# A decoder layer with a scan loop: attention steps moved to other units, value sums on TensorE, four pairs of moments on ScalarE

### What is the reference?

```python
# x: (4, 256, 256); ctx: (4, 256, 128)
qkv = einsum('lne,fe->lnf', x, weight_qkv)        # 16 heads of 16; attention is over l (4 positions), causal
attn = softmax(where(causal, einsum('lnhd,mnhd->nhlm', q * SCALE, k), -inf))
x = layernorm(x + einsum('lne,fe->lnf', einsum('nhlm,mnhd->lnhd', attn, v), weight_out))

# the second sublayer: a state-space scan over ctx, with x as the gate z
u = silu(conv1d(in_proj_w @ ctx) + conv_b);  dt, B, C = split(x_proj_w @ u)
delta = softplus(dt_proj_w @ dt + dt_proj_b);  A = -exp(A_log)          # 16 states
state = state * exp(delta * A) + (delta * u) * B;  y = sum_n state * C + D * u
x = layernorm(x + y * silu(x))

# the third: gate, up and down with weights rounded to -1, 0, 1 and activations to 8 bits
x = layernorm(x + qlinear(silu(qlinear(x, w_gate)) * qlinear(x, w_up), w_down))
```

### What was edited?

The queries, keys and values of tiles 2 to 5 are made in units 0 to 3 through `p_y`, so that the first state sums come one unit later; only tiles 6 and 7 stay in units 13 to 17. Query position 2 moves from units 16 to 25 to units 8 to 18. GpSimd forms the products of shares and values, and no longer adds them: TensorE adds over m in PSUM, in matmuls with the identity that also turn the result. Mean and variance of pairs 2 and 3 of the first norm and 0 and 1 of the second are formed by ScalarE sums (`stats` there, `root_act` on GpSimd). At the start, eight matmuls on ones are run first, ScalarE's table loads and copies have another order, and the two Softplus of the second half become two biased copies and one Softplus. In the third sublayer several steps have another order, and the last tile is rounded, turned and multiplied in halves.

```diff
...
+VSLOT = (0, 0, 2, 0)
...
-        prod = sb("prod", [P, 4, 2 * E])
-        o_sb = sb("o_sb", [P, 2, 2 * E])
+        prod = sb("prod", [P, 6, 2 * E])
...
-            for c in range(2):
-                sp.dma_start(ctx_sb[:, cols(c)], ctxt[:, cols(c)]).then_inc((s_ctx0, s_ctx1)[c], 16)
+            sp.dma_start(ctx_sb[:, cols(0)], ctxt[:, cols(0)]).then_inc(s_ctx0, 16)
             sp.dma_start(par_sb[:], par).then_inc(s_par, 16)
+            sp.dma_start(ctx_sb[:, cols(1)], ctxt[:, cols(1)]).then_inc(s_ctx1, 16)
...
+            pe.wait_ge(s_const, 1)
+            for k in range(8):
+                pe.matmul(p_t[:, cols(1)][:, 0:P], ones[:], ones[:], start=True, stop=True)
...
+            def key_value(t, dst):
+                qkv_piece(t, dst, E, 3 * E).then_inc(s_qkv, 1)
...
+            def qkv_tile(t):
+                qkv_piece(t, p_y[:, 0:BANK], 0, BANK)
+                qkv_piece(t, p_y[:, BANK:3 * E], BANK, 3 * E).then_inc(s_qkv, 1)
...
-                    pe.wait_ge(s_soft, 2)
+                    pe.wait_ge(s_qkv_sb, 6)
...
+            def turn_values():
                 for tt in range(2):
                     for e in range(2):
-                        src = (qkv[:, tt, 2 * E + e * P:2 * E + (e + 1) * P] if l == 0 else
-                               o_sb[:, l % 2, tt * E + e * P:tt * E + (e + 1) * P])
-                        mm = pe.transpose(p_x[:, e * 2 * P + tt * P:e * 2 * P + (tt + 1) * P], src, ident[:])
+                        mm = pe.transpose(p_x[:, e * 2 * P + tt * P:e * 2 * P + (tt + 1) * P],
+                                          qkv[:, tt, 2 * E + e * P:2 * E + (e + 1) * P], ident[:])
+                mm.then_inc(s_ot, 1)
...
+            def turn_o(l):
+                pe.wait_ge(s_pv, l)
+                for tt in range(2):
+                    for e in range(2):
+                        for m in range(l + 1):
+                            mm = pe.matmul(p_x[:, e * 2 * P + tt * P:e * 2 * P + (tt + 1) * P],
+                                           prod[:, VSLOT[l] + m, tt * E + e * P:tt * E + (e + 1) * P], ident[:],
+                                           start=(m == 0), stop=(m == l))
...
+                if j == 4:
+                    sum_state(0)
+                if j >= 4:
...
-                    query_key(3)
+                    pe.wait_ge(s_soft, 2)
+                    qkv_tile(2)
                 if j == 1:
-                    value(3)
+                    pe.wait_ge(s_qkv_sb, 3)
+                    qkv_tile(3)
                 if j == 2:
-                    pe.wait_ge(s_qkp_sb, 2)
-                    turn_o(0)
+                    pe.wait_ge(s_qkv_sb, 4)
+                    pe.wait_ge(s_xt1, 16)
+                    qkv_tile(4)
                 if j == 3:
+                    pe.wait_ge(s_qkv_sb, 5)
+                    qkv_tile(5)
+                    turn_values()
+                if j == 4:
...
+                    pe.wait_ge(s_ddiag, 1)
+                    d_u(0)
...
+                    query_key(6)
...
+                    pe.wait_ge(s_qkp_sb, 4)
+                    turn_o(2)
+                if j == 18:
+                    out_proj(2)
...
-                if j == 24:
+                if j == 26:
                     pe.wait_ge(s_x2, 2)
-                    turn_o(2)
-                if j == 25:
-                    out_proj(2)
-                if j == 28:
-                    pe.wait_ge(s_res1, 3)
+                    turn_o(3)
+                if j == 27:
+                    out_proj(3)
...
+            def turn_last(q):
+                pe.wait_ge(s_hq_dve, q + 1)
+                dst = p_t[:, cols(1 - q)].bitcast(BF16)
+                for j in range(4 * q, 4 * q + 4):
+                    mm = pe.transpose(dst[:, j * P:(j + 1) * P], hq[:, 1, j * P:(j + 1) * P], ident_bf[:])
+                mm.then_inc(s_hqtp, 1)
...
-            pe.wait_ge(s_res1, 4)
+            pe.wait_ge(s_xqt, 1)
             pe.wait_ge(s_dbu, UNITS)
             gate_mm(0)
             sum_state(UNITS - 3)
             pe.wait_ge(s_scan, UNITS - 1)
             up_mm(0)
+            pe.wait_ge(s_gate, 1)
+            gate_mm(1)
             sum_state(UNITS - 2)
             sum_state(UNITS - 1)
-            gate_up(1)
+            pe.wait_ge(s_hid, 1)
+            up_mm(1)
...
+            def biased(h):
+                act.wait_ge(s_dt, 3 + h)
+                act.activation(delta[:, h, cols(1)], p_x, ACT.Identity, bias=par_sb[:, h, DC + 1:DC + 2]).then_inc(s_dt_sb, 1)
...
+            tap(0, 0)
+            tap(1, 0)
+            link(act.activation(a_neg[:], par_sb[:, :, DC + 3:], ACT.Exp))
+            link(act.activation(a_neg[:], a_neg[:], ACT.Copy, scale=-1.0))
+            tap(0, 1)
+            tap(1, 1)
+            link(act.activation(spare[:, 0:1], mhalf[:, 0:1], ACT.Silu))
...
             act.activation(u[:, :, cols(0)], conv[:, :, cols(0)], ACT.Silu).then_inc(s_u, 1)
-            link(act.activation(a_neg[:], par_sb[:, :, DC + 3:], ACT.Exp))
-            link(act.activation(a_neg[:], a_neg[:], ACT.Copy, scale=-1.0))
-            dt_out(0, p_b[:, 2 * BANK:3 * BANK])
-            bc_out(0, p_b[:, 2 * BANK:3 * BANK])
+            act.activation(spare[:, 1:2], mhalf[:, 0:1], ACT.Softplus)
+            key_value_out(0, p_t[:, cols(1)])
+            dt_out(0, p_t[:, cols(0)])
+            high_out(0, p_t[:, cols(0)])
...
+            def stats(a, p, n):
+
+                if n > 1:
+                    act.wait_ge(s_ssq, 2 * (n - 1))
+                for t in range(2 * p, 2 * p + 2):
+                    act.activation(junk[:, t % 2, :], a[:, t, :], ACT.Copy, accum_out=tsum[:, t:t + 1]).then_inc(s_tsum, 1)
+                act.wait_ge(s_tsum, 2 * n)
+                act.activation(nmean[:, pair(p)], tsum[:, pair(p)], ACT.Copy, scale=-1.0 / E).then_inc(s_nmean, 1)
+                act.wait_ge(s_nmean, n)
+                for t in range(2 * p, 2 * p + 2):
+                    ins = act.activation(junk[:, t % 2, :], a[:, t, :], ACT.Square, bias=nmean[:, t:t + 1],
+                                         accum_out=ssq[:, t:t + 1])
+                    ins.then_inc(s_ssq, 1)
...
-            qkv_out(2)
+            act.wait_ge(s_split, 1)
+            rows_out(0, p_t[:, cols(0)])
...
+            key_value_out(1, p_x)
...
+                    qkv_out(2)
+                    act.wait_ge(s_conv, 12)
+                    act.activation(u[:, :, cols(1)], conv[:, :, cols(1)], ACT.Silu).then_inc(s_u, 1)
+                    qkv_out(3)
...
+                    qkv_out(4)
+                if i == 4:
+                    qkv_out(5)
...
+                if i in (8, 9):
+                    biased(i - 8)
                 if i == 10:
+                    act.wait_ge(s_dt_sb, 2)
+                    act.activation(delta[:, :, cols(1)], delta[:, :, cols(1)], ACT.Softplus).then_inc(s_soft, 1)
...
-                    probs(2)
+                    act.wait_ge(s_res1, 3)
+                    stats(x1, 2, 1)
+                if i == 22:
+                    act.wait_ge(s_x2, 1)
+                    stats(x2, 0, 2)
+                    standardise1(2)
+                if i == 23:
+                    act.wait_ge(s_x2, 2)
+                    stats(x2, 1, 3)
+                    probs(3)
...
+                if i == 30:
+                    act.wait_ge(s_res1, 4)
+                    stats(x1, 3, 4)
+                if i == 31:
                     x_out(0, p_x)
-                if i == 30:
-                    o_out(3)
+                    standardise1(3)
...
+            def root_act(n, lo, k, to, signal):
+
+                some = slice(lo, lo + k)
+                pool.wait_ge(s_ssq, 2 * n)
+                link(pool.tensor_scalar(vv[:, some], ssq[:, some], 1.0 / E, LN_EPS, ALU.mult, ALU.add))
+                link(pool.tensor_tensor(rstd[:, some], vv[:, some], mhalf[:, 0:k], ALU.pow))
+                pool.tensor_tensor(to[:, some], nmean[:, some], rstd[:, some], ALU.mult).then_inc(signal, 1)
...
-                if i == 6:
+                if i == 7:
                     shares(1)
-                    link(weighted(flat(0, 2), 1, 0, 2))
-                if i == 7:
-                    pool.tensor_tensor(o_sb[:, 1, :], prod[:, 0, :], prod[:, 1, :], ALU.add).then_inc(s_pv, 1)
-                if i == 10:
-                    pool.wait_ge(s_soft, 4)
+                    weighted(flat(VSLOT[1], 2), 1, 0, 2).then_inc(s_pv, 1)
+                if i == 8:
+                    pool.wait_ge(s_qkv_sb, 6)
+                    query_keys(2, 0, 2, 2)
+                if i == 9:
+                    query_keys(2, 2, 1, 4)
+                if i == 11:
+                    pool.wait_ge(s_soft, 3)
                     pool.tensor_tensor(du[:, :, cols(1)], delta[:, :, cols(1)], u[:, :, cols(1)],
                                        ALU.mult).then_inc(s_du1, 1)
+                    centre(2)
...
-                if i in (13, 14, 15):
-                    weight_clip(i - 13)
...
```

(134 more changed lines are left out.)

266 lines of the change are left out of this document (114 added, 152 removed).

### Where does the old version spend its time?

The page is one execution under the profiler, slowest core; times in us unless marked ns, Lnnn a source line. Parts: engine busy times, 40 slices in busy tenths (PEclk is TensorE's granted clock), DMA queues, the critical chain, the costliest instruction groups (busy, mean ns, idle before and its releaser), DMA issues.

```text
span 218.4 us, 1870 instructions
## 1 busy us (share of the span) xinstructions
PE 157.2 (72%) x524; PEld 75.6 (35%) x524; DVE 180.6 (83%) x223; ACT 142.2 (65%) x188; POOL 144.2 (66%) x138
## 2 busy tenths in 40 slices
PE   1989559997896999579539349527699737698560
PEld 0324333332453434225214035203354414355250
DVE  0797799999999999889999949984575997649994
ACT  6579992979993999997222345455415477756860
POOL 6000169568949789999799995799854244227762
PEclk9999966999999999889996959985799995879998
DMA  6999431213123112222211211111000000000102
GB/s 168 315 432 385 148 96 48 98 48 99 56 59 86 48 56 81 56 48 70 77 48 48 48 48 48 48 48 50 0 0 0 3 0 0 0 2 27 48 24 96
DMA packets 7977, 16.70 MB, mean 76 GB/s; under 512 B 1016, under 2 KB 2304, under 8 KB 7456
## 3 DMA queue, kind: packets, MB, share of 16 engines
q1 hardware_dynamic: 7968, 16.59, 22.7%
HBM read 15.47 MB, written 1.11 MB: 76 GB/s over the span
## 4 chain that ended last, share of the span: by engine, by line
DVE 41%; POOL 16%; PE 15%; issue 14%; ACT 11%; DMA 1%; POOLq 0%; DVEq 0%; SPq 0%; ACTq 0%
DVE state L1014 17%; DVE p_b L1006 5%; PE p_y L309 5%; POOL cs L823 5%; DVE hmax L1161 3%; DVE cs L1156 3%; ACT wraw L606 3%; ACT decay L585 2%; DVE delta L981 2%; POOL prod L800 2%; POOL wraw L830 2%; PE p_b L363 2%; DVE bn L1037 2%; PE p_y L466 2%; PE p_g L331 2%
## 5 line engine op out<-in xcount | busy, mean ns | idle before, releaser
L823 POOL TENSOR_TENSOR cs<-state,c_ring 128x1024 f32<-128x1024 f32 (+1 forms) x32 | 74.9, 2339 | 41.7 <-DMA c_ring<-bc_dram 21.5
L1014 DVE TENSOR_TENSOR_SCAN state<-decay,p_b 128x1024 f32<-128x1024 f32 x32 | 72.9, 2279 | 1.7 <-ACT decay L585 1.7
L309 PE MATMUL p_y<-cs,ident 128*128 128x512 f32 x128 | 68.4, 662 | 1.7 <-DVE y L1064 1.7
L585 ACT ACTIVATE decay<-delta,a_neg 128x510 f32<-128x510 f32 x64 | 42.4, 710 | 15.0 <-DVE state L1014 14.9
L1006 DVE TENSOR_TENSOR p_b<-du,p_g 128x1024 f32<-128x1024 f32 x32 | 39.1, 1223 | 11.4 <-PE p_g L290 10.0
L309 PEld LDWEIGHTS p_y<-cs,ident 128*128 128x128 f32 x128 | 27.5, 215 | 25.1 <-issue 20.1
L290 PE MATMUL p_g<-bc,sel 96*128 96x512 bf16 x32 | 13.5, 420 | 13.1 <-DVE p_b L1006 13.0
L242 PE MATMUL p_g<-wqkv_sb,xt_sb 128*128 128x512 f32 (+1 forms) x40 | 15.3, 505 | 3.0 <-ACT qkv L537 2.6
L1156 DVE TENSOR_TENSOR cs<-u,p_b 128x1024 f32<-128x1024 f32 x8 | 9.7, 1213 | 8.0 <-PE p_b L363 5.8
L723 ACT ACTIVATE u<-p_g,gscale 128x1024 f32<-128x1024 f32 x8 | 8.9, 1108 | 10.2 <-PE p_g L356 10.2
L925 POOL TENSOR_SCALAR wraw<-state 128x1024 bf16<-128x1024 f32 x7 | 7.3, 1043 | 12.0 <-ACT state L730 12.0
(11 more groups left out here) (159 smaller groups left out, 269.0 us busy)
## 6 DMA issues: line engine op xcount, KB each, us to landing
c_ring<-bc_dram SPq DMA_DIRECT2D x32, 256.0 KB, 3.1
xt_sb<-xt SPq DMA_DIRECT2D x2, 512.0 KB, 7.4
x_sb<-x SPq DMA_DIRECT2D x1, 1024.0 KB, 8.7
wraw<-wgate SPq DMA_DIRECT2D x1, 1024.0 KB, 10.5
wraw<-wup SPq DMA_DIRECT2D x1, 1024.0 KB, 12.4
wraw<-wdown SPq DMA_DIRECT2D x1, 1024.0 KB, 14.2
out<-decay SPq DMA_DIRECT2D x8, 128.0 KB, 1.9
wqkv_sb<-wqkv SPq DMA_DIRECT2D x1, 768.0 KB, 6.5
```

Source lines behind the costliest of these rows:

```text
L309: mm = pe.matmul(p_y[:, cols(h)], ident[:], cs[:, i % CSLOTS, cols(h)], start=(n == 0), stop=(n == DS - 1))
L585: ins = act.activation(decay[:, k, h, :, 1:S], delta[:, h, cols(c)].rearrange("p (b s) -> p b s", b=2)[:, :, 1:S], ACT.Exp, scale=a_neg[:, ...
L823: pool.tensor_tensor(cs[:, k, 0:n * BANK].rearrange("p (h t) -> p h t", h=n), state[:, b, 0:n * BANK].rearrange("p (h t) -> p h t", h=n), ...
L1014: dve.tensor_tensor_scan(state[:, i % STATES, :], decay[:, i % 2].rearrange("p h b s -> p (h b s)"), inj(i), 0.0, ALU.mult, ALU.add).then_ ...
```

### What were the times without the change?

| | |
|---|---|
| time, median of 3 runs | 222.65 us (220.67 to 222.78) |
| the profiled execution's own time | 220.51 us |
| its span in the profile | 218.4 us |
| busy: TensorE (PE) | 157.2 us, 72% of the span |
| busy: VectorE (DVE) | 180.6 us, 83% |
| busy: ScalarE (ACT) | 142.2 us, 65% |
| busy: GpSimd (POOL) | 144.2 us, 66% |
| chain that ended last | DVE 41%, POOL 16%, PE 15%, issue 14%, ACT 11% |

### What was expected?

VectorE was taken to set the pace once the scan loop runs. Gains of 6 + 3.5 + 1 + 1.5 = 12 us, cut to 11 for new waits, gave 211.5 us, range 204 to 218.

### What happened to the run time?

Faster: a run takes 5.0% less time than it did.

The changed kernel took 210.72 us (median of 4 runs, 209.42 to 211.81) beside 221.66 us of the kernel before (4 runs): ratio 0.9503, 95% interval 0.9413 to 0.9593. A second set on another chip gave 0.9536 (0.9447 to 0.9626); one of its four runs, 214.6 us, fell into a slower state of the chip and is left out of that ratio. The profiled execution took 211.47 us, with a span of 209.8 us against 218.4.

A forecast was written before the change was run, and what follows sets the result against it.

The forecast's parts named there:

- the third sublayer's new order: Feed-forward part after the loop: its reordered end and halved last tile may give 1 to 2 us, counted as 1.5.
- the late waits: Last third of the scan loop: VectorE idles 9.35 us for PE before three injections; about 6 us expected back.
- the moments: Sums of four tile pairs move from VectorE to slack ScalarE: 3 to 4 us gained, counted as 3.5.
- the start: Start and first units: some 2 us leave the starting chain, two further projection tiles load PE; only 1 us counted.
- new waits: Some of the 12 us expected lost where ScalarE's sums delay the decays, leaving 11.
- The strongest way to the other side: Full PE queue in first units and ScalarE's added 3 us per pair delay scans beyond the gain; ends near 225 us.

### Why was the prediction right, and which of its terms were wrong?

The forecast was 211.5 us and the time 210.72; the direction and the size were right. The main cause is that VectorE's scan loop, from the first scan to the last, went from 141.9 us to 133.7. In the loop two moves did it. With the value sums on TensorE alone it took 137.4 us (4.5 less), and with the moments of four pairs on ScalarE too it took 133.8 (3.6 less), as short as in the whole change. The new order of the loop's units with the new start, without these two, left it at 141.2: up to the twentieth scan 6.5 us longer, from there on 7.1 shorter.

By measured time the order and the start are worth as much as the two moves all the same. Alone they took 214.86 us against 221.14 (6.6 us less), the sums and moments alone 214.25 (6.9 less), and all of them together, with the third sublayer in its old order, 206.20 against 222.64 (16.4 less). Of the 6.6 us one profile shows 2.0 before the first scan, 0.7 in the loop and 2.0 in the third sublayer, whose order was not changed there; where the rest lies is not shown.

That the total came within 0.8 us is in part luck. All but the third sublayer's new order gained 16.4 us where the forecast had 9.5 (6 for the late waits, 3.5 for the moments, 1 for the start, less 1 for new waits), and that new order lost about 5 us where it had a gain of 1.5. Some 2.5 of the 16.4 lie in the third sublayer itself, which in its old order went from 53.2 to 50.7 us; no term stood for that.

**The late waits, 6 of 9.35 us expected back.** The forecast said that VectorE's three waits late in the loop go when the adds of the value sums leave GpSimd and the third attention result (query position 2) is formed earlier. The size was right: from the twentieth scan on VectorE's waits for PE fell from 9.3 to 3.9 us, and to 2.3 in a second profile of the changed kernel. The reason given was half right, as PE's timeline of the kernel before shows:

```profile
128.60 1.09 PE L324 MATMUL p_g<-ident,o_sb 128*128 128x128 f32 x4 [6.64 <-POOL o_sb L902]
...
148.65 1.11 PE L348 MATMUL p_g<-ident_bf,qkv 128*128 128x128 bf16 x8 [5.56 <-POOL qkv L858]
...
155.20 0.63 PE L324 MATMUL p_g<-ident,o_sb 128*128 128x128 f32 x4 [2.17 <-POOL o_sb L916]
```

The first and the third stand are for the adds (L902, L916). With the sums on TensorE alone the first shrank from 6.64 to 0.77 us, and VectorE's wait of 3.15 us was gone. But the forecast put all three on attention results, and the second, 3.58 us of VectorE's, stood behind the turning of the rounded tokens, where PE waited 5.56 us for GpSimd's integers (L858). With the sums alone 3.46 us of it were left, the third wait grew from 2.62 to 3.77, and 7.2 of the 9.3 us remained. The wait for the integers went with the new order, in which PE turns these tokens two units later: with the order and the start alone PE doesn't wait for them either, and VectorE's late waits were still 8.3 us. With sums and order together, VectorE forming the moments as before, 2.3 us were left. So the late waits needed both parts, where the forecast had the adds pay for most.

In the loop the sums gave 4.5 us in the old order and 4.8 in the new one (141.2 to 136.4), as long as VectorE formed the moments, and 2.4 to 3.5 once ScalarE did (136.1 to 133.7 and 132.6). By total time they seem worth 7.4 us in the old order and 2.4 in the whole change; but of the 7.4 the profile has 2.5 in the third sublayer, and the 2.4 is not clear of noise (0.9571 to 0.9647 against 0.9413 to 0.9593).

**The moments, 3 to 4 us.** Right. With VectorE's moments put back the changed kernel was 4.65 us slower (3.9 against its second set) and its loop 2.7 us longer (136.4 against 133.7). In the old order they shortened the loop by 3.6 us, but 1.0 of it came back as a longer wait before the first product after the loop (3.26 against 2.22 us). ScalarE's sums did not delay the decays, for which about 1 us of loss had been set aside: VectorE waited 0.5 us for decays in the first part of the loop, and not at all in the second, where the sums stand.

**The start and the first units, 1 us gained.** The forecast had 2 us from an earlier start, less 1 for the fuller PE queue of the first units. The start was right: the first scan began 2.0 us earlier, 3.1 in the second profile. The price was too low: at its twentieth scan the changed kernel was 3.0 us behind the kernel before (102.71 against 99.70), so this part of the loop had become 5.0 us longer. VectorE's waits for PE there rose from 0.7 to 6.0 us. Of these 1.8 stand where the four projection tiles put each row of B, the matmul that every unit's injection needs, behind 2.85 us of matmuls; 1.5 in the next two units, behind the put-off state sums; 1.3 at the matmuls of the last two tiles; and 1.4 behind the third attention result, which now comes here. VectorE's work rose by 1.3 us too. The other side of this move is that the second part is 13.1 us shorter instead of the 9.5 that the waits and the moments together had promised.

**The third sublayer, 1 to 2 us gained.** Wrong in sign. The forecast had its reordered steps and the halved last tile as a gain. With the old order of that sublayer put back, and all else changed, the kernel took 206.20 us, ratio 0.9279 against 0.9503: its new order costs about 5 us, and the whole change would have been that much better without it. In the profiles the stretch after the last scan is 54.8 us with the new order and 50.7 with the old. Read at VectorE's eight products of gate and up, the 4.0 us are lost in four places: 0.9 before the first product (2.7 us after the last scan instead of 1.8), where ScalarE now forms the second gates of z, 1.06 us, ahead of the first gate; 1.1 from the first to the second (5.6 instead of 4.5), since the last state sums stand on PE behind a gate that waits for ScalarE; 1.1 from the second to the fifth (20.7 instead of 19.6), where the token scales now wait 2.46 us for the normalised tokens; and 1.0 to the eighth, whose cause was not read. The waits in the first and the third place, from VectorE's timeline of the changed kernel:

```profile
157.77 1.22 DVE L1247 TENSOR_TENSOR cs<-u,p_b 128x1024 f32<-128x1024 f32 x1 [1.73 <-ACT u L805]
...
171.91 0.69 DVE L1162 TENSOR_REDUCE xmax<-x_sb 128x2 f32<-128x512 f32 x1 [2.46 <-ACT x_sb L685]
```

The halved last tile brought nothing: 13.2 us from the eighth product to the end, against 13.3 with the tile whole. Against the kernel before the loss looked like only 1.5 us, because the old order of this sublayer took 53.2 us there.

So one term had the wrong sign, the third sublayer, and one price was too low, that of the first units; a second part of the loop that gained more than was counted paid for them. The strongest way to the other side that was named, a full PE queue in the first units with ScalarE's sums delaying the scans, was real in its first half: of 5.3 us of new waits some 3 stand in these units, and they lost against the rest. ScalarE's sums took 2.3 us per pair and delayed no decay.

The granted clock is a part of some waits of PE. In the kernel before, the 6.64 us of waiting were followed by matmuls at a mean granted clock of 0.63 (128.5 to 133.0 us), the four matmuls of a state sum taking 2.85 us instead of 1.88. By the Trainium skill, page "TensorE: Matmul & The Clock Gate", Part 1, an idle array is brought down to 1.2 GHz and activity releases it to 2.4. The trace of the kernel before agrees, since eight matmuls of one shape in the third sublayer took 1.91 us after an idle 4.88 us and 1.04 us later on.

What stays open: the order and the start alone timed 0.970, about 6.6 us, while their profile shows 4.7 us less span than that of the kernel before; that profiled execution of the kernel before (220.51 us) lay 0.6 to 2.1 us under its medians. The start was not tried apart from the order, nor the earlier third result apart from the four tiles. And the third sublayer in one and the same order takes 53.2 and 54.5 us in two kernels and 50.7 to 51.2 in three others. Most of that lies at its fifth product, which comes 7.7 and 7.9 us after the fourth in the two longer cases and 5.9 to 6.3 in the others. In the ten microseconds after PE's long idle time there the granted clock was 0.67 in both longer cases and 0.70, 0.81 and 0.85 in the others. Why the clock came back later wasn't tried.

### What carries over to other kernels?

Where an engine in order serves several chains, ask of each wait which instruction stands at the head of its queue, not which chain one has in mind, and follow the releaser one step further: one of three waits that looked alike was another chain's. Price the parts of a large change apart: here a loss of 5 us lay hidden in a gain of 11, and showed only when one part was put back. Read what a part is worth from the stretch in which it acts, beside the total: by total time the value sums seemed to give 7.4 us in one kernel and 2.4 in another, while of the loop they took 4.5 us in the old order and 4.8 in the new. And work taken off the pacing engine just before a wait for another engine is no gain: 1.0 us of moments came back as 1.0 us of a longer wait. A part that shifts work ahead, as the new order did, has to be read on both sides of the shift.

### What did the runs show of the hardware?

The same 32 matmuls with the identity, which sum four tiles and turn them, took 5.44 us in one profile of the changed kernel and 3.81 us in another, with PE's wait before them 2.31 and 2.29 us. The granted clock in the stretch was 0.69 in the first:

```profile
132.60:138.10 5.50, 5.46 (x33) 5.47 (x34) 2.20 (x2) 1.18 (x2) 4.56 (x2) 0.69 0.21 68
```

and 1.00 in the second:

```profile
132.00:136.00 4.00, 3.92 (x34) 3.92 (x35) 2.24 (x2) 1.31 (x4) 3.84 (x2) 1.00 0.21 50
```

VectorE's wait behind them was 3.54 and 1.90 us: the same program differs by 1.6 us in one place, after idle times of PE that differ by 0.02 us. What let the clock fall in one execution and not in the other is not shown. In the kernel before with the sums on TensorE alone, where the third sublayer took 50.7 us, the ten microseconds after an idle 4.88 us of PE had a granted 0.85 (first below), against 0.67 in the kernel before, where it took 53.2 (second). Over its whole span the former's profiled execution had a mean granted clock of 0.942, the other three of that run 0.916 to 0.919, so its 50.7 us may not be usual.

```profile
177.30:187.30 10.00, 7.74 (x54) 5.04 (x55) 6.45 (x18) 8.21 (x12) 2.58 (x5) 0.85 0.01 2
```
```profile
181.70:191.70 10.00, 7.85 (x41) 4.85 (x42) 6.27 (x17) 7.06 (x9) 2.46 (x5) 0.67 0.00 0
```

A change of ScalarE's table costs 1.28 us here and no more. The timeline of the changed kernel:

```profile
17.90 0.69 ACT L589 ACTIVATE delta<-p_y,par_sb 128x512 f32<-128x512 f32 x1 [0.17 <-PE p_y L274]
18.67 1.28 ACT L629 ACT_TABLE_LOAD   x1
19.96 1.33 ACT L629 ACTIVATE decay<-delta,a_neg 128x510 f32<-128x510 f32 x2
```

The load starts 0.08 us after the end of the activation before it and the next one 0.01 us after its end. The Trainium skill, page "ScalarE: Activation LUTs", section "What ACT_TABLE_LOAD costs", has the same 1283 ns, but adds a drain of 1380 ns to every switch; this trace shows none, and the measurement decides.
